# V formed with its weights stationary, q and k kept in place at once, and two sets of residual tiles in turn

**Trace summary.** The page is one execution under the profiler, slowest core; times in us unless marked ns, Lnnn a source line. Parts: engine busy times, 40 slices in busy tenths (PEclk is TensorE's granted clock), DMA queues, the critical chain, the costliest instruction groups (busy, mean ns, idle before and its releaser), DMA issues.

```text
span 3004.9 us, 64111 instructions
## 1 busy us (share of the span) xinstructions
PE 2741.8 (91%) x22016; PEld 2455.5 (82%) x22016; DVE 1453.8 (48%) x2436; ACT 801.7 (27%) x1793; POOL 605.6 (20%) x737
## 2 busy tenths in 40 slices
PE   8998999999999999999999989999899989989863
PEld 8997888878888788888888878887888879889642
DVE  2226434564446543465444744448344474445763
ACT  1214212342223321233222422225222242223410
POOL 0001211221222211121221211112121222221331
PEclk9999999999999999999999999999999999999986
DMA  5540888868888688887888868887698878887899
GB/s 185 160 154 16 291 298 279 284 222 287 298 303 275 229 296 277 298 278 231 299 294 293 279 217 292 309 297 258 235 301 305 305 238 280 290 286 248 292 394 390
DMA packets 284107, 808.87 MB, mean 269 GB/s; under 512 B 20992, under 2 KB 21632, under 8 KB 283904
## 3 DMA queue, kind: packets, MB, share of 16 engines
q1 hardware_dynamic: 148736, 537.66, 49.2%
q10 hardware_dynamic: 135168, 268.45, 29.5%
HBM read 537.59 MB, written 268.44 MB: 268 GB/s over the span
## 4 chain that ended last, share of the span: by engine, by line
PE 41%; DMA 34%; issue 13%; DVE 5%; POOL 2%; SPq 1%; ACT 1%; POOLq 0%; DVEq 0%; ACTq 0%
PE psum L396 26%; DMA out<-x 18%; DMA x<-x 14%; PE psum L381 7%; DVE x L713 3%; PE psum L417 2%; PE psum L509 2%; DMA out<-QK 2%; POOL pr L324 1%; PE psum L407 1%; PE psum L447 1%; PE psum L453 1%; PE psum L487 1%; POOL s_hl L300 1%; SPq L212 1%
## 5 line engine op out<-in xcount | busy, mean ns | idle before, releaser
L396 PE MATMUL psum<-wqkv,x 128*128 128x192 f32 x8192 | 1453.8, 333 | 99.6 <-DMA x<-x 69.8
L396 PEld LDWEIGHTS psum<-wqkv,x 128*128 128x128 f32 x8192 | 1379.9, 195 | 138.8 <-issue 115.6
L713 DVE SCALAR_TENSOR_TENSOR x<-psum,bias_o,x 128x1024 f32<-128x1024 f32 x472 | 605.5, 1284 | 320.3 <-DMA x<-x 190.2
L746 DVE TENSOR_TENSOR qk_t<-psum,bias_qkv 128x256 f32<-128x256 f32 x512 | 217.1, 424 | 922.4 <-PE psum L396 922.4
L381 PE MATMUL psum<-s_hl,wo_hi 128*128 (+1 forms) x1024 | 471.8, 461 | 95.6 <-DVE x L713 57.1
L601 ACT ACTIVATE v_t<-psum 128x128 f32<-128x128 f32 x512 | 142.0, 277 | 1478.2 <-DVE qk_t L746 1478.1
L381 PE MATMUL psum<-s_hl,wo_lo 128*128 (+1 forms) x1024 | 414.8, 405 | 0.0
L300 POOL TENSOR_TENSOR s_hl<-S_late,s_hl (+1 forms) x182 | 232.4, 1277 | 725.1 <-ACT s_hl L581 681.2
L279 POOL COPY QK<-qk_t 128x512 f32 (+1 forms) x256 | 149.7, 615 | 914.0 <-DVE qk_t L746 914.0
L381 PEld LDWEIGHTS psum<-s_hl,wo_hi 128*128 128x128 f32 x1024 | 200.6, 196 | 160.5 <-DVE x L713 77.0
L381 PEld LDWEIGHTS psum<-s_hl,wo_lo 128*128 128x128 f32 x1024 | 201.7, 197 | 24.1
(11 more groups left out here) (39 smaller groups left out, 1882.9 us busy)
## 6 DMA issues: line engine op xcount, KB each, us to landing
x<-x ACTq DMA_DIRECT2D x256, 1024.0 KB, 7.3
x<-x SPq DMA_DIRECT2D x472, 512.0 KB, 6.3
out<-x SPq DMA_DIRECT2D x472, 512.0 KB, 7.2
QK<-x SPq DMA_DIRECT2D x40, 512.0 KB, 5.7
out<-QK SPq DMA_DIRECT2D x40, 512.0 KB, 8.1
wqkv<-wqkv_t SPq DMA_DIRECT2D x1, 384.0 KB, 7.1
qk_t<-wo_t SPq DMA_DIRECT2D x2, 128.0 KB, 8.0
bias_qkv<-qkv_b SPq DMA_DIRECT2D x1, 64.0 KB, 7.3
```

The costliest lines, as they stand in the source:

```text
L396: last = nc.tensor.matmul(bank[p % 2][:, r * 3 * D:(r + 1) * 3 * D], x1[slot][:, k, at:at + W], wqkv[:, k, :], start=(k == 0), stop=(k == ...
L713: nc.vector.scalar_tensor_tensor(out=x_in, in0=ps.rearrange("p a n -> p (a n)"), scalar=bias_o[:, o:o + 1], in1=x_in, op0=ALU.add, op1=ALU ...
L746: nc.vector.tensor_tensor(qk_t[:, :, j:j + 2, 2 * p // PAIRS, :], bank[p % 2][:, 0:6 * D].rearrange("p (r q d) -> p q r d", r=2, q=3)[:, 0:2],
```

**Old kernel.**

| | before |
|---|---|
| time, median of 3 runs | 3004.48 us (2992.23 to 3007.21) |
| profiled execution: time / span | 3006.85 us / 3004.9 us |
| mean granted TensorE clock | 0.966 |
| PE / PEld busy | 2741.8 us (91%) / 2455.5 us (82%) |
| DVE / ACT / POOL busy | 1453.8 / 801.7 / 605.6 us |
| moved by DMA | 808.87 MB, mean 269 GB/s |
| chain that ended last | PE 41%, DMA 34%, issue 13%, DVE 5% |

**Reference program.**

```python
# x: (8, 512, 128, 128); qkv_w: (192, 512); out_w: (512, 64); gamma = 0.5
qkv = einsum('bchw,oc->bohw', x, qkv_w) + qkv_b
q, k, v = split(qkv, 3, axis=1)                        # 64 channels each
attn_h = softmax(einsum('bqhw,bkhw->bwqk', q, k))      # 64 x 64, summed over h: one for each column w
out_h = einsum('bwqk,bkhw->bqhw', attn_h, v)
attn_v = softmax(einsum('bqhw,bkhw->bhqk', q, k))      # one for each row h
out_v = einsum('bhqk,bkhw->bqhw', attn_v, v)
out = einsum('bchw,oc->bohw', gamma * (out_h + out_v), out_w) + out_b + x
```

**Modification.** q and k are formed as before, but with 128 moving columns, and VectorE writes them straight into `QK`, four rows at once; the copies on GpSimd and `qk_t` are gone. V is formed with its 64 weight columns stationary and x moving (256 columns), two rows to each half of the output partitions, which leaves it as the transpose did; V's transposes and `v_t` are gone. The probabilities are normalised on GpSimd before they are transposed, two 64-wide blocks in one transpose instead of one. The exponent is taken in place (`es` is gone), and `bd` lies in `pt[1]`. The memory holds a second set of `x2`: the load for step t+1 is issued right behind the store of step t, into the other set. At the end there are seven sets instead of six. TensorE's row steps are written out instead of looped.

```diff
-SETS = 6
+SETS = 7
-        x2 = [sb(f"x2_{o}", [P, ROWS * W]) for o in range(OC)]
+        x2 = sb("x2", [P, 2, OC, ROWS * W])
 # SyncE: residual loads and stores, one row step
             def load(b, s, o, t):
-                sp.wait_ge(stored[o], 16 * t + 1)
-                sp.dma_start(x2[o][:], xo[b, o, :, ...]).then_inc(x2_loaded[o], 16)
+                sp.dma_start(x2_set(t, o), xo[b, o, :, ...]).then_inc(x2_loaded[o], 16)
             def step(b, s, following):
                 t = b * STEPS + s
                 for o in range(OC):
                     sp.wait_ge(added, OC * t + o + 2)
-                    sp.dma_start(yo[b, o, :, ...], x2[o][:]).then_inc(stored[o], 16)
-                    if o > 0:
-                        load(*following, o - 1, t + 1)
-                load(*following, OC - 1, t + 1)
+                    sp.wait_ge(stored[o], 16 * t + 1)
+                    sp.dma_start(yo[b, o, :, ...], x2_set(t, o)).then_inc(stored[o], 16)
+                    load(*following, o, t + 1)
 # GpSimd
-            def copy_qk(b, s):
-                ...
+            def norm_rows(b, s):
+                pool.wait_ge(v_rs, b * STEPS + s + 2)
+                nc.gpsimd.tensor_tensor(pr[0][:], pr[0][:], rs[0][:]..., ALU.mult).then_inc(v_norm, 1)
 # TensorE
-            def qkv(b, s, p):
...
-                for r in range(2):
-                    at = (2 * p % CHUNK + r) * W
+            def qk_rows(b, s, p):
...
+                for r in range(2 * p % CHUNK, 2 * p % CHUNK + 2):
                     for k in range(KT):
-                        last = nc.tensor.matmul(bank[p % 2][:, r * 3 * D:(r + 1) * 3 * D],
-                                                x1[slot][:, k, at:at + W], wqkv[:, k, :],
+                        last = nc.tensor.matmul(bank[slot][:, r * 2 * D:(r + 1) * 2 * D],
+                                                x1[slot][:, k, r * W:(r + 1) * W], wqkv[:, k, 0:2 * D],
                                                 start=(k == 0), stop=(k == KT - 1))
+            def v_rows(b, s, slot):
+                t = b * STEPS + s
+                if slot == 0:
+                    pe.wait_ge(v_stored, t + 1)
+                half = CHUNK // 2 * W
+                for k in range(KT):
+                    for a in range(2):
+                        last = nc.tensor.matmul(vt_ps[a * D:(a + 1) * D, slot * half:(slot + 1) * half],
+                                                wqkv[:, k, 2 * D:3 * D], x1[slot][:, k, a * half:(a + 1) * half],
+                                                start=(k == 0), stop=(k == KT - 1))
+                last.then_inc(vt_done, 1)
             def exps_t(b, s):
-                pe.wait_ge(v_exp, t + 2)
+                pe.wait_ge(v_norm, t + 2)
...
-                for j in range(PAIRS):
-                    last = nc.tensor.transpose(pt_ps[0:D, j * P:(j + 1) * P], pr[0][:, j, :], ident[:])
+                for m in range(PAIRS // 2):
+                    last = nc.tensor.transpose(pt_ps[:, m * P:(m + 1) * P], pr[0][:, 2 * m:2 * m + 2, :], ident[:])
 # TensorE, step(b, s, lag, beside)
                 for p in range(PAIRS):
-                    qkv(b, s, p)
-                    if lag and p == 0:
+                    qk_rows(b, s, p)
+                    if p == 1:
+                        v_rows(b, s, 0)
+                    if lag and p == 2:
                         exps_t(b, s - 1)
-                    if lag and p == 1:
+                    if lag and p == 3:
                         apply_rows(b, s - 1)
                     if beside is not None:
                         project(b - 1, beside, p)
+                v_rows(b, s, 1)
                 pe.wait_ge(v_sub, t + 1)
...
-                        last = nc.tensor.transpose(vt_ps[:, j * P:(j + 1) * P], v_t[:, j, :, :], ident[:])
 # TensorE, image(b, second)
-                    with pe.Fori(1, STEPS // ROUND) as r:
+                    for r in range(STEPS // ROUND):
                         round_of_steps(b, r)
 # ScalarE, step: x1's loads are issued when V of the slot is formed
-                for p in range(PAIRS):
-                    act.wait_ge(qk_kept, t * PAIRS + p + 2)
-                    nc.scalar.activation(v_t[...], bank[p % 2]..., ACT.Copy).then_inc(v_kept, 1)
...
+                act.wait_ge(vt_done, t * SLOTS + 2)
+                if following:
+                    load_x1(*following, 0)
...
+                act.wait_ge(vt_done, t * SLOTS + 3)
+                if following:
+                    load_x1(*following, 1)
 # VectorE, step
-                for p in range(PAIRS):
-                    dve.wait_ge(qkv_done, t * PAIRS + p + 2)
-                    nc.vector.tensor_tensor(qk_t[:, :, j:j + 2, 2 * p // PAIRS, :], bank[p % 2]..., bias2, ALU.add)
+                for slot in range(SLOTS):
...
+                    dve.wait_ge(qkv_done, t * SLOTS + slot + 2)
+                    nc.vector.tensor_tensor(QK[:, :, bass.ds(s * ROWS + slot * CHUNK, CHUNK), :],
+                                            bank[slot][:]..., bias2, ALU.add).then_inc(qk_kept, 1)
```

More of the change, by code:

```diff
@@ L81, in axial_attention @@
         x1 = [sb(f"x1_{i}", [P, KT, CHUNK * W]) for i in range(SLOTS)]
-        x2 = [sb(f"x2_{o}", [P, ROWS * W]) for o in range(OC)]
-        x_end = [[x2[o][:] for o in range(OC)],
-                 [x1[o // 2][:].rearrange("p k n -> p (k n)")[:, o % 2 * ROWS * W:(o % 2 + 1) * ROWS * W]
+        x2 = sb("x2", [P, 2, OC, ROWS * W])
+        x_end = [[x2[:, n, o, :] for o in range(OC)] for n in range(2)]
+        x_end += [[x1[o // 2][:].rearrange("p k n -> p (k n)")[:, o % 2 * ROWS * W:(o % 2 + 1) * ROWS * W]
                   for o in range(OC)]]
         x_end += [[QK[:].rearrange("p q r d -> p (q r d)")[:, (n * OC + o) * ROWS * W:(n * OC + o + 1) * ROWS * W]
-                   for o in range(OC)] for n in range(SETS - 2)]
-        qk_t = sb("qk_t", [P, 2, PAIRS, 2, D])
+                   for o in range(OC)] for n in range(SETS - 3)]
         s_hl = sb("s_hl", [P, 2, 2, PAIRS * W], F32R)
-        v_t = sb("v_t", [P, PAIRS, 2, D])
-        es = [sb(f"es{i}", [P, GPAIRS, D]) for i in range(2)]
         pr = [sb(f"pr{i}", [P, GPAIRS, D]) for i in range(2)]
@@ L99, in axial_attention @@
         rs = [sb(f"rs{i}", [P, GPAIRS]) for i in range(2)]
-        bd = sb("bd", [P, PAIRS, 2 * D])
         pt = [sb(f"pt{i}", [P, GW, D]) for i in range(2)]
-        wo_raw = qk_t[:, 0, :, :, :].rearrange("p j a d -> p (j a d)")
+        bd = pt[1][:].rearrange("p (j a) d -> p j (a d)", a=2)
+        wo_raw = V[:, 0, :, :, :].rearrange("p w j c -> p (w j c)")
         psum = ctx.enter_context(nc.psum_tensor("psum", [P, 8, 512], F32))
@@ L135, in axial_attention @@
         v_rs = sem("v_rs")
+        v_norm = sem("v_norm")
         pv_done = sem("pv_done")
+        bd_zero = sem("bd_zero")
         bd_ready = sem("bd_ready")
@@ L207, in _, with x2_set @@
             opened(sp, *stored)
+            def x2_set(t, o):
+                return x2[:, bass.ds(t & 1, 1), o, :].rearrange("p i n -> p (i n)")
             def load(b, s, o, t):
-                sp.wait_ge(stored[o], 16 * t + 1)
-                sp.dma_start(x2[o][:], xo[b, o, :, bass.ds(s * (ROWS * W), ROWS * W)]).then_inc(x2_loaded[o], 16)
+                sp.dma_start(x2_set(t, o), xo[b, o, :, bass.ds(s * (ROWS * W), ROWS * W)]).then_inc(x2_loaded[o], 16)
             def step(b, s, following):
@@ L218, in step @@
                     sp.wait_ge(added, OC * t + o + 2)
-                    sp.dma_start(yo[b, o, :, bass.ds(s * (ROWS * W), ROWS * W)], x2[o][:]).then_inc(stored[o], 16)
-                    if o > 0:
-                        load(*following, o - 1, t + 1)
-                load(*following, OC - 1, t + 1)
+                    sp.wait_ge(stored[o], 16 * t + 1)
+                    sp.dma_start(yo[b, o, :, bass.ds(s * (ROWS * W), ROWS * W)], x2_set(t, o)).then_inc(stored[o], 16)
+                    load(*following, o, t + 1)
             for o in range(OC):
@@ L229, in _, with load_end @@
                 step(b, STEPS - 1, (b + 1, 0))
-            def load_end(s):
-                for o in range(OC):
[L235 to L245, removed]
+            def load_end(s, o):
+                n = s % SETS
+                if s >= SETS:
+                    sp.wait_ge(end_stored[n][o], stores(n, s // SETS))
+                sp.dma_start(x_end[n][o], xo[B - 1, o, :, s * ROWS * W:(s + 1) * ROWS * W])\
+                  .then_inc(end_loaded[n][o], 16)
+            for o in range(OC):
+                sp.wait_ge(stored[o], 16 * (B - 1) * STEPS + 1)
+                load_end(1, o)
+            sp.wait_ge(vt_done, B * STEPS * SLOTS + 1)
+            for o in range(OC):
+                load_end(2, o)
+            sp.wait_ge(eh_done, B * GROUPS + 1)
+            for s in range(3, SETS):
+                for o in range(OC):
+                    load_end(s, o)
             for s in range(STEPS):
@@ L250, in _ @@
```

(183 more changed lines are left out.)

25 lines of the change are left out of this document (7 added, 18 removed).

**Outcome.** Change in run time: +1.7%.

The changed kernel took 3054.20 us (median of 4 runs, 3039.82 to 3056.68), the kernel before, run beside it, 3000.61 us: a ratio of 1.017, 95% interval 1.0127 to 1.0213. It is slower, by 1.3 to 2.1%. The profiled execution took 3056.68 us with a span of 3054.5 us.

What follows compares the result with a forecast made beforehand. TensorE (17 us) and DMA (18.4 us) were taken to bound a row step, with a residual wait on top. Removing it gives 16 us an image, transposes and unrolling perhaps 4; seven images, 140 us: 2870 us, range 2760 to 2990.

Steps and rivals of the forecast that it cites:

- 17 us of TensorE: Row step between image middles: q/k/v products 10.4 us, four projections 3.7, V's transposes 0.7, row attention about 2.1.
- 18.4 us of all DMA engines: Row step with residual work: 2.1 MB for x1 in 6.9 us plus 4.2 MB for residuals in 11.5 us.
- the second residual set: Row steps: residual loads go out a step ahead, their wait leaves; round about 72 to 68 us, 16 us an image.
- that loop: Residual tiles in row steps: a tile is stored, then reloaded (8.38 us landing) before its addition, and PE waits.
- TensorE's work: Row step's q, k and V products hardly change: old 11.1 us, new 10.9 to 12.3, V 3.5 to 4.9.
- Halved transposes and unrolled loops: TensorE's transposes and written-out row steps: perhaps 4 us more gained per image.
- The stronger one: V's halves run in turn, 6.9 us a step; PE bounds steps at about 19 us, about 3110 us; slower overall 0.17.
- The lesser one: x1's loads land later behind residual loads now always queued; no size given; slower overall 0.17.
- 62 to 64 us: Round of four row steps between image middles: what either limit, TensorE or DMA, allows, against about 72 us taken.

**Why the prediction was wrong.**

The forecast was 2870 us, a gain of about 4.5%; the change measured 1.7% slower (3054.20 against 3000.61 us).

**The main cause of the outcome.** The change forms V of the second x slot at the very end of a row step, behind a row attention and a projection that don't need the slot. So the slot's only memory comes free later (8.9 us behind its first use, against 6.9 us before: the hold), and the load of the next step follows in series: 8.9 us of hold and 9.7 us of load are the step of 18.6 us that the chain of waits shows. TensorE's wait for these loads rose from 69.8 to 198.5 us, and the row steps of seven images took 73.6 us more. Moving that one V ahead of the two others, with nothing else changed, gave 2896.83 us, 3.3% faster than the kernel before (a ratio of 0.967, interval 0.9643 to 0.9698), with a wait for x1 of 70.2 us. Giving the freed memory to two more x slots instead of a second residual set, and leaving V late, gave 2827.93 us (0.9444), with a wait of 23.7 us. The two cut the wait in different ways, and both turn the loss into a gain.

**The step that failed.** The prediction set each step by the larger of two throughputs, 17 us of TensorE and 18.4 us of all DMA engines, and let the second residual set bring a round of four steps from 72 to 68 us (three steps with residual work at 18.4, one without at 13). For x1 it checked no buffer's own loop, from first read to last read to the landing of the next load; for the residual tiles it had seen that loop. The order of the products in the diff gives the longer hold of the second slot, but not how much it would cost: with the median landing of the kernel before, 7.3 us, the loop would be 16.2 us, and only with an x1 load like the one at 732.11 us in its chain of waits (9.43 us) is it 18.3. The round became 72.6 us (290.5 / 4). In the changed kernel's chain the second slot is begun at 722.88, 741.53, 758.08, 776.70 and 796.34 us: 18.65, 16.55, 18.62 and 19.64 us apart. No step comes near 13, and the loop of 18.65 us itself is hardly longer than the forecast's 18.4.

The start was too high as well: a round of the kernel before took 70.0 us (280.0 / 4) in the mean and not 72, so a round of 68 would have been a gain of 2 us and not of 4.

**The second residual set.** The prediction let its loads go out a step ahead and their wait leave, worth 16 us an image. VectorE's wait for residual loads did fall from 190.2 to 14.9 us, but not by that set: with one set put back it was 18.9 us and the time 3059.32 us, the same within the intervals, since steps that wait for x1 leave time for a store and a reload anyway. With the second slot's V early the mechanism is there: the wait was 257.4 us with one set and 13.0 us with two, and the second set was worth 2.3% (2966.23 to 2896.83 us). The term was also sized too high. TensorE's wait for the residual additions in the kernel before was 57.1 us in all, and all its idle time in the row steps of seven images was 101.5 us (1960.1 less 1858.6 busy), less than the 112 us that the second set was to give.

**TensorE's work.** This part held. Eight V products of 256 columns took 1.90 us, so 3.8 us a step, at the low end of the forecast 3.5 to 4.9: the two column halves ran beside each other. Had they run in turn, eight would have taken 3.5 us, an estimate by columns from eight products of 192 columns in 2.60 us before. q and k took 1.78 us for eight products, 7.1 us a step against 7.4 forecast. With V that is 10.9 us against 11.1 before. The Trainium skill, in "TensorEngine Tiling (Array Packing)", section "Tiling Modes", says that 128x64 makes two tiles that operate independently; the trace agrees, with those 1.90 us. Halved transposes and unrolled loops, given 4 us an image together, were not run alone, so that term stays open.

**The named ways to slower.** The stronger one, V's halves in turn at 3110 us, did not happen. The lesser one named x1's loads, but as landing later behind queued residual loads. They landed a little later (8.5 against 7.3 us in the median), yet with one residual set put back, and so no loads queued ahead, it was 8.3 us and the wait the same, 196.8 us. What counted was when they were issued. Why they land later than before in both of these kernels stays open. With V early the loads queued ahead did lengthen the landing, from 7.4 to 8.3 us, and the time fell all the same. The Trainium skill, in "DMA: Bandwidth & Descriptors", section "Rules for kernel authors", advises to issue a DMA early and wait late; the runs agree: with four x slots the loads landed in 10.6 us in the median, later than in any other of these kernels, and that was the fastest.

**The limits themselves.** A round of 62 to 64 us was given as what either engine allows. With four x slots and one residual set a round took 63.9 us (255.4 / 4), also under the 68 us forecast for the change, so those limits were sized well; the changed kernel just wasn't held by them.

**What to carry to other kernels.**

Beside the throughput of each engine, work out each buffer's own loop: from its first read to its last read, to the next load's landing; a single-buffered tile bounds the step by that sum, whatever else is idle. When a change adds a reader to a loaded tile or moves its last reader, put that reader next to the others and ahead of work that doesn't need the tile. Freed memory belongs to the buffer whose loop sets the step: here two more x slots made the kernel 5.6% faster than the kernel before, where a second residual set gave nothing until x was released earlier.

**What the hardware showed that was not expected.**

The waits went with a lower TensorE clock. In the row steps of images 1 to 7 the granted clock averaged 0.951 in the changed kernel, 0.977 before, and 0.987 with the second slot's V formed early. Behind the wait that ended at 741.49 us, the first eight q and k products took 3.57 us, against 1.78 us in the middle of a step: half the rate, so the 1.2 GHz level instead of 2.4 (the granted clock was 0.55 from 741.5 to 745.1 us), after TensorE had stood idle for 3.83 us. An estimate of what the clock took, as if TensorE had worked through all the slow time in both kernels, is (1 - 0.951) x 290.5 less (1 - 0.977) x 280.0, some 8 of the 10.5 us that an image lost; the rows give the clock to two digits, which leaves a microsecond or so either way. How much of the loss is the wait itself and how much the clock was not tried apart; both fell together when V was formed early.

Going from 128x64 products (V's) back to whole ones cost a little: a projection right behind V took 1.12 to 1.13 us against 0.93, as in these lines of the chain of the kernel with the second slot's V early.

```profile
734.80 1.12 PE psum L432 x8
735.92 0.93 PE psum L382 x4
...
742.17 1.88 PE psum L411 x16
744.04 1.12 PE psum L382 x4
```

The first line is the row attention behind V: 1.12 us, against 0.93 where it follows q and k. The Trainium skill, in "TensorEngine Tiling (Array Packing)", section "Tiling Modes", says that a change of tiling mode drains the engine; these 0.2 us agree with that.
